# Local attention: the empty turn at the end of a layer's head moves in front of the second half's mixing

**Trace summary.** One profiled execution on the slowest core, in us unless ns is written; L12 is line 12 of the kernel. 1 busy time (PEld: TensorE's weight loads), 2 busy tenths in 40 slices (PEclk: granted clock), 3 DMA queues, 4 the chain that ended last, 5 costly groups with the idle time before them and its releaser, 6 DMA issues.

```text
span 4746.4 us, 65642 instructions
## 1 busy us (share of the span) xinstructions
PE 4071.2 (86%) x24740; PEld 2951.0 (62%) x24740; DVE 2620.1 (55%) x6085; ACT 1858.3 (39%) x3931; POOL 964.7 (20%) x806
## 2 busy tenths in 40 slices
PE   5999999987788888888888886888688787699997
PEld 3777777766566666666666665555455565586665
DVE  2899999884455555556554554776433454421113
ACT  1666666643354444445454442222233332112221
POOL 0333333330222222323222320000000000230005
PEclk7999999998899999999999997777899899699999
DMA  3000000002000000000000001000000102111113
GB/s 113 2 2 3 2 2 2 1 1 87 2 1 1 1 1 1 1 1 1 1 1 1 1 1 65 5 4 2 1 0 1 59 6 96 50 58 47 45 46 117
DMA packets 73909, 98.74 MB, mean 21 GB/s; under 512 B 8044, under 2 KB 62336, under 8 KB 73472
## 3 DMA queue, kind: packets, MB, share of 16 engines
q1 hardware_dynamic: 63648, 74.08, 4.7%
q0 software_dynamic: 6144, 16.79, 1.1%
q10 hardware_dynamic: 3808, 3.67, 0.2%
HBM read 63.31 MB, written 31.20 MB: 20 GB/s over the span
## 4 chain that ended last, share of the span: by engine, by line
PE 51%; DVE 25%; issue 14%; ACT 7%; POOL 3%; SPq 1%; DMA 1%; DVEq 0%; POOLq 0%; ACTq 0%; another core or an unknown queue 0%
PE psum L2481 7%; PE psum L1496 5%; PE psum L2492 4%; PE psum L2367 4%; DVE arena L2119 3%; DVE arena L764 3%; ACT arena L2528 3%; PE psum L1511 3%; DVE arena L2128 2%; PE psum L2454 2%; PE psum L596 2%; PE psum L2425 2%; PE psum L1468 2%; PE psum L518 2%; PE psum L537 2%
## 5 line engine op out<-in xcount | busy, mean ns | idle before, releaser
L2481 PE MATMUL psum<-arena 128*128 128x256 f32 (+1 forms) x1536 | 385.5, 410 | 45.6 <-ACT arena L2550 42.0
L2481 PEld LDWEIGHTS psum<-arena 128*128 128x128 f32 (+1 forms) x1536 | 293.4, 195 | 134.1 <-ACT arena L2550 50.8
L2060 POOL TENSOR_TENSOR arena<-arena 128x1024 f32<-128x1024 f32 x128 | 281.3, 2213 | 362.0 <-ACT arena L1979 184.6
L2367 PE MATMUL psum<-arena,hT 128*128 128x512 f32 x768 | 346.2, 601 | 0.7 <-ACT hT L2504 0.7
L2528 ACT ACTIVATE arena<-arena,small 128x256 f32<-128x256 f32 (+1 forms) x512 | 225.3, 442 | 210.2 <-DVE small L2654 210.2
L368 POOL TENSOR_TENSOR rstd<-variance,minus_half 128x2 f32<-128x2 f32 x128 | 91.1, 712 | 983.3 <-DVE variance L354 983.3
L1496 PE MATMUL psum<-arena 128*128 x568 | 266.9, 592 | 0.0
L1904 PE MATMUL psum<-hT,arena 128*128 128x256 f32 x1024 | 242.1, 389 | 16.5 <-DVE arena L2086 16.5
L2577 POOL TENSOR_TENSOR arena<-arena 128x256 f32<-128x256 f32 x256 | 193.8, 785 | 275.5 <-ACT arena L2509 275.5
L2367 PEld LDWEIGHTS psum<-arena,hT 128*128 128x128 f32 x768 | 142.0, 191 | 166.6 <-issue 165.4
L2581 POOL TENSOR_TENSOR small<-small,minus_half 128x16 f32<-128x16 f32 x64 | 210.7, 3292 | 106.8 <-DVE small L2614 106.8
(11 more groups left out here) (307 smaller groups left out, 8981.2 us busy)
## 6 DMA issues: line engine op xcount, KB each, us to landing
arena<-L_sorted SPq DMA_DIRECT2D x71, 128.0 KB, 2.1
L_sorted_out<-arena SPq DMA_DIRECT2D x71, 128.0 KB, 1.7
L_sorted<-arena SPq DMA_DIRECT2D x17, 512.0 KB, 6.7
arena<-in_ctx SPq DMA_DIRECT2D x64, 77.0 KB
arena<-in_L3f_g SPq DMA_DIRECT2D x9, 512.0 KB, 8.7
arena<-in_L3f_u SPq DMA_DIRECT2D x9, 512.0 KB, 8.7
arena<-in_L3f_d SPq DMA_DIRECT2D x9, 512.0 KB, 9.5
out<-X SPq DMA_DIRECT2D x16, 256.0 KB, 2.5
```

Of the source, the lines that this page charges most:

```text
L2060: pool.tensor_tensor(S[hh], x, y, ALU.add).then_inc(S_l.ready, 1)
L2367: ins = pe.matmul(bank(c0 + c), hT[:, k, j * P:(j + 1) * P], wt["wqkv"][:, k, c * INNER:(c + 1) * INNER], start=k == 0, stop=k == KD - 1)
L2481: ins = pe.matmul(psum[0:M, c0 + c, 0:TOK], wt["w1"][:, k, at + m * P:at + m * P + M], hsT[:, k, :], start=k == 0, stop=k == KD - 1)
```

**Starting point.**

| what | value |
|---|---|
| median of 3 runs | 4749.01 us (4739.89 to 4755.07) |
| profiled execution | 4748.31 us, span 4746.4 us |
| granted TensorE clock, mean | 0.919 |
| PE busy | 4071.2 us (86%) |
| DVE, ACT, POOL busy | 55%, 39%, 20% |
| first and last L2481 | 1285.6 and 2891.4 us |

**Task.**

```python
for l in range(DEPTH):                       # DEPTH = 2
    h = shift_token(x); q, k, v = split(h @ wqkv)
    q, k = rotary_xpos(l2norm(q) * qs, l2norm(k) * ksc)
    sim  = einsum('bhwid,bhwjd->bhwij', q * 8.0, k_around)   # window and the one before
    attn = softmax(where(mask, -max, sim))
    x = x + einsum('bhwij,bhwjd->bhwid', attn, v_around) @ wo
    h = layernorm(shift_token(x)) @ w1 + b1
    x = x + (h[a] * gelu(h[g])) @ w2 + b2
```

**Patch.** In the TensorE program of a layer's head, one of the two empty turns behind the second mixing is placed between the second transposes and that mixing. The programs of the other engines are the same.

```diff
                 for g in (2, 3, 4, 5):
                     turn(g)
                 yield
+                yield
                 for g in (3, 4, 5):
                     taken(pe, GROUP_BANK[g], i, f"p{g}{L}")
                 mix(1, 2)
-                yield
                 yield
```

**Forecast.** TensorE's instruction order was taken to set the pace where the change acts. From 4749 us, plus 3 us (following stream) and plus 12 us (leading stream) gave 4764 us, range 4750 to 4782.

**After the run.** The edit hardly moved the run time (+0.27%).

The changed kernel takes 4763.92 us (median of 12 runs, 4753.28 to 4767.09); the kernel before took 4748.85 us in the same 12 rounds. The ratio is 1.0027, 95% interval 1.0016 to 1.0038, so some 13 us (8 to 18) or 0.27% more. The profiled execution took 4766.55 us, with a span of 4764.7 us.

The account below looks back on a forecast made before the run.

Parts of the forecast that it names:

- two terms: Local attention's stage: following stream about plus 3 us over 15 passes, leading stream plus 12 us.
- A delay on TensorE is passed on whole: Where the change acts, TensorE waits on ScalarE or VectorE work it released shortly before, so its delays pass on fully.
- The leading stream: about 0.8 us a pass, 12 us: The other stream's second feed-forward product comes first and waits about 0.8 us for its last gated product; 15 passes, plus 12.
- The mixing covers nothing in its new place: Leading stream: behind the second feed-forward product the mixing hides no wait; the output projection's first half does not need it.
- The following stream: two kinds of pass that alternate: Moved q and k transposes need VectorE's scaling; passes alternate between minus 0.3 and plus 0.6 us, about plus 3 over 15.
- first kind: Following-stream pass where scaling ends as late as the mixing starts: first wait stays, 0.34 us goes, minus 0.3.
- second kind: Following-stream pass where scaling ends 1.3 us after the mixing could start: that wait opens, about 0.7 closes, plus 0.6.
- The way to the other side: Earlier scaling lets transposes cover the 0.9 to 1.0 us copy wait in all following passes; leading gap halves; about 4740 us.
- the leading gap: Leading stream: TensorE's wait of about 0.8 us ahead of the other stream's second feed-forward product.

**Why the prediction was right, and where its terms were off.**

The main cause of the longer time: in the leading stream, the second mixing had stood between the other stream's first feed-forward products and its second one, and so had covered the time that VectorE needs to gate the last of the first products. With the mixing moved behind the product, TensorE sits 0.66 us there in each pass, 10.6 us in all against 0.7 us before. The leading stream's move alone made the kernel 0.22% slower (4761.63 us against 4752.10 us for the kernel before in the same rounds, ratio 1.0022, 1.0013 to 1.0030); the changed kernel with only that wait placed later, ahead of the first matmul that needs the product, lost nothing (4745.34 us, ratio 0.9981), and the same edit of the kernel before did nothing (4749.16 us, 0.9997, 0.9988 to 1.0007).

- **The total.** Forecast 4764 us in a range of 4750 to 4782, slower by over 0.3% at 0.50 and within 0.3% at 0.44; measured 4763.92 us, slower by 0.27% with an interval from 0.16% to 0.38%, which takes in both. The total fits better than its two terms do, and a fit to 0.1 us is luck: the kernel before itself had a median of 4748.85 us in 12 runs and 4752.10 us in the 35 of the later rounds.
- **A delay on TensorE is passed on whole.** Right: behind the leading stream's output projection the way to the next pass took 53.57 us before and 53.58 us after, so nothing there gave the time back.
- **The leading stream: about 0.8 us a pass, 12 us.** Right in mechanism and size. In passes at equal clock (0.95 granted in that part) the way from the following stream's output projection to the second feed-forward product (L2492) shrank by 1.01 us (33.06 to 32.05, and 34.56 to 33.55 in every other pass), while the way from there to the leading output projection grew by 1.87 us (5.96 to 7.83): 0.86 us a pass, 12.9 us in 15. With the wait placed later, 0.71 us of it went (31.31 and 7.86 us in the same places), close to the 0.66 us of idle time; 0.15 us a pass stayed, and that is the new order's. Why the new order costs that is not shown.
- **The mixing covers nothing in its new place.** Right: the output projection's first half needs only the first mixing's result, and no wait stands ahead of the projection (L2454) before or after.
- **The following stream: two kinds of pass that alternate, minus 0.3 and plus 0.6 us, together 3 us.** The swap of waits was right: the wait for the copied probabilities gave way to one for the scaled q, and the wait ahead of the second transposes went. What failed is what makes the kinds, and with it that they alternate, which was read from two passes: in the kernel before 8 of 15 are of the first kind and 7 of the second, five of these in a row. That they alternate in the changed kernel from its second pass on is luck. VectorE finishes the scaled q 5.34 us behind the start of the first mixing in both passes that were looked at (2355.87 - 2350.53 and 2457.86 - 2452.52), and what differs is the clock at which TensorE runs the 16 transposes of probabilities between, 3.40 us with a granted clock of 0.65 in one, 2.00 us at 1.00 in the other. Slow transposes hide the wait for q, fast ones lay it open.
- **The price of the second kind** was 2.0 us, not 0.6: from the start of the first mixing to the output projection 10.69 us, against 8.72. The waits are as forecast (2.36 us in place of 1.01, and 0.76 gone: plus 0.6), but behind the wait of 2.36 us the granted clock was 0.64, so 8 transposes took 1.97 us instead of 1.09 and the mixing 2.54 instead of 1.97: 1.4 us more. In the changed kernel with the wait for the last gated product placed later, one pass had the same wait (2.37 us) and kept the clock at 1.00; it took 9.25 us, 0.5 more than 8.72, as forecast. So the forecast had the wait right and had no term for the clock. The Trainium skill, "TensorE: Matmul & The Clock Gate", section "HAM oscillation — how this bites in real kernels", tells of a kernel in which idle gaps between bursts of matmuls, longer than this wait, send the engine back to its slow level at the head of each burst; the 1.97 us behind the 2.36 us agree in kind, and the pass at full clock shows that this wait alone doesn't decide it.
- **The first kind** brought minus 0.4 us (9.24 us, against 9.46 to 9.84, mean 9.64, before), near the forecast.
- **What that term came to.** In the changed kernel's profile 7 of 15 passes are of the second, dear kind, and the part from the first mixing to the output projection grew by 0.72 us a pass, about 11 us; 4 to 5 us of it came back further on, where passes of the kernel before had had their slow stretch (33.8 to 34.1 us instead of 33.1 in that part). With the following stream's move alone only 2 of 15 were dear, and the time didn't grow (4746.19 us, ratio 0.9991, 0.9981 to 1.0001). So this term hangs on the clock, and between about minus 4 us (that ratio) and plus 6 us (that profile) the runs don't fix it; 13 us less the leading stream's 10 leaves some 3 us for it, within what is uncertain.
- **The way to the other side** (the scaling comes earlier, so that the transposes cover the wait for the copies in all following passes, and the leading gap is half as long: 4740 us) did not come about: the transposes waited 0.78 us or more for the scaled q in every pass, and the leading gap was 0.66 us.

**What to carry to other kernels.**

An instruction list in which two streams alternate has fillers: work without a wait of its own that stands between a producer's release and the consumer that waits for it. Before a piece is moved, ask at both ends what it covers where it stands and what is ready where it goes; here the same move added nothing to the whole time that the runs show in one stream (ratio 0.9991, 0.9981 to 1.0001) and cost 0.86 us a pass in the other. And a wait for several products should stand ahead of the first matmul that reads the last of them, not ahead of the group: placed so, it took back 0.71 of the 0.86 us, and in the kernel before, where other work covered it, it changed nothing (ratio 0.9997).

**What the runs showed of the hardware that was not expected.**

The same instructions behind the changed stage took 1826.8 to 1838.8 us in the profiles of six kernels (before, changed, each stream's move alone, and the first two with the later wait), and what differs in the rows is TensorE's clock. Two windows of the kernel before, the next stages (span, busy time of each engine, granted clock, DMA share, GB/s):

```profile
2907.70:3376.20 468.50, 365.51 (x3196) 245.88 (x3197) 311.65 (x530) 106.85 (x160) 25.25 (x36) 0.73 0.05 16
3376.20:4119.70 743.50, 568.15 (x4376) 425.46 (x4375) 320.12 (x871) 211.53 (x423) 54.70 (x77) 0.89 0.09 30
```

and the same in the changed kernel with the later wait:

```profile
2912.40:3376.20 463.80, 359.10 (x3196) 241.47 (x3197) 311.63 (x530) 106.80 (x160) 25.22 (x36) 0.74 0.05 15
3376.20:4114.10 737.90, 562.68 (x4375) 422.20 (x4374) 320.16 (x870) 211.24 (x423) 54.64 (x77) 0.90 0.09 30
```

The first of them took 463.8 to 464.8 us in three profiles and 468.4 to 468.5 in the other three. With windows of 8 us added up (each us below full clock counted as twice what is missing), its time at the low level was 253 us before and 238 us with the later wait, that of the second window 170 and 154 us. VectorE's and ScalarE's busy time is the same to 0.1 us in the first window. So a part that the change doesn't touch moved the span by 12 us, as much as the effect that was looked for: differences of this size are read from the stage itself, beside the whole time. The clock's pattern changes from run to run of one kernel: the 35 runs of the kernel before took 4743.64 us at a mean granted clock of 0.920 to 4765.40 us at 0.915, and over them the time falls as the clock rises (correlation -0.80). Which stages bear it in each run is left open, since each kernel was profiled once. The Trainium skill, "TensorE: Matmul & The Clock Gate", section "Part 1: The HAM clock gate (the "warmup" mystery)", says of a kernel's start that how many matmuls run at the slow level differs from run to run; the spread of these 35 runs agrees in kind, over the whole kernel.
